# The last group's u remainders, normalizations and output banks in a graph attention kernel

### Which function is being tuned?

```python
z_l = h @ W_lang.T;  z_g = h @ W_grav.T;  v = h @ W_V.T
zn  = z_l / max(norm(z_l), EPS)
A_l = max(zn @ zn.T, 0) * not_eye
d2  = max(sq + sq.T - 2 * z_g @ z_g.T, 0)          # sq = row sums of z_g * z_g
A_g = exp(-d2 / (2 * sigma * sigma)) * not_eye
K   = w_l * row_stochastic(A_l * mask) + (1 - w_l) * row_stochastic(A_g * mask)
out = layernorm(x + (K @ v) @ W_O.T)               # over the 512 features
```

### What does the change do?

GpSimd no longer subtracts the last group's u remainders 1 to 3; VectorE does, out of the PSUM bank, in the order u 1 behind the distances, u 2 behind K, u 3 behind K's remainder, and ScalarE's copies of u for GpSimd go. Group A's variance and shift are no longer taken in two halves (tiles 0 and 1 while K is made, 2 and 3 later) but for four tiles at once, behind the residuals of A and the first of B_; so GpSimd's four normalizations of A all lie behind it. The last group's four output products go to the transposes' bank and ring banks 0 to 2. The five idle matrix products wait for u 0's remainder and write ring bank 0.

```diff
-        O_BANKS = {A: (o_bank, p_bank[0], p_bank[1], o_bank), B_: (ring[0], p_bank[0], p_bank[1], o_bank)}
+        O_BANKS = {A: (o_bank, p_bank[0], p_bank[1], o_bank), B_: (turn_bank, ring[0], ring[1], ring[2])}
...
             def normalize(t):
-                pool.wait_ge(shift_ready, A + 1 + t // 2)
+                pool.wait_ge(shift_ready, A + 1)
...
-            def last_u_lo(t):
-                pool.wait_ge(u_raw_done, t)
-                nc.gpsimd.tensor_tensor(u_lo[1][:, t, :], x_in[:, t, :], u_hi[1][:, t, :],
-                                        ALU.subtract).then_inc(u_lo_done, 1)
...
                 inverse_norms(B_)
-                last_u_lo(1)
-                last_u_lo(2)
-                inverse_deviations(A, 0, 2)
+                inverse_deviations(A)
                 normalize(0)
-                last_u_lo(3)
                 normalize(1)
-                inverse_deviations(A + 1, 2, 4)
-                inverse_deviations(A + 2, T, T + 1)
+                inverse_deviations(A + 1, T, T + 1)
                 normalize(2)
-                inverse_deviations(A + 3, T + 1, T + 2)
+                inverse_deviations(A + 2, T + 1, T + 2)
                 normalize(3)
-                inverse_deviations(A + 4, T + 2, T + 3)
-                inverse_deviations(A + 5, T + 3, T + 4)
+                inverse_deviations(A + 3, T + 2, T + 3)
+                inverse_deviations(A + 4, T + 3, T + 4)
...
-            def keep_u(t):
-                nc.scalar.copy(x_in[:, t, :], bank_of(B_, ("u", t), True)[:]).then_inc(u_raw_done, 1)
...
                 of_b("u", 1)
-                keep_u(1)
                 exponential(B_)
                 squares(A, 0, 1)
                 of_b("u", 2)
-                keep_u(2)
                 of_b("u", 3)
-                keep_u(3)
                 kernel_hi(B_)
...
                 distances(B_, after_b)
+                of_b("u", 1)
                 row_sums(B_, after_b)
-                layer_variance(T * A + 2, 0, 2)
                 row_scales(after_b)
-                layer_shift(A + 1, 0, 2)
                 scale_rows(after_b)
                 mix_kernels()
+                of_b("u", 2)
+                kernel_lo(B_)
+                of_b("u", 3)
                 add_residual(A, 0, 2, winding=True)
-                kernel_lo(B_)
                 add_residual(A, 0, 3, winding=True)
                 add_residual(B_, 1, 0, winding=True, at=T)
-                layer_variance(T * B_, 2, 4)
+                layer_variance(T * B_)
                 add_residual(B_, 1, 1, winding=True, at=T)
-                layer_shift(A + 2, 2, 4)
+                layer_shift(A + 1)
                 layer_variance(T * B_ + 1, T, T + 1)
                 add_residual(B_, 1, 2, winding=True, at=T)
-                layer_shift(A + 3, T, T + 1)
+                layer_shift(A + 2, T, T + 1)
...
-                    if g == A or t == 0:
-                        pe.wait_ge(ring_lo, uses_to(g, ("u", t), True))
-                    else:
-                        pe.wait_ge(u_lo_done, t)
+                    pe.wait_ge(ring_lo, uses_to(g, ("u", t), True))
...
-                    if g == B_:
-                        pe.wait_ge(o_added, T * A + t + 1)
...
-                pe.wait_ge(u_raw_done, 1)
+                pe.wait_ge(ring_lo, uses_to(B_, ("u", 0), True))
                 for _ in range(IDLE):
-                    nc.tensor.matmul(bank_of(B_, ("u", 1), True)[:], warm[:, 0:P], warm[:], start=True, stop=True)
+                    nc.tensor.matmul(ring[0][:], warm[:, 0:P], warm[:], start=True, stop=True)
```

More of the change, by code:

```diff
@@ L219, in graph_attention_kernel @@
         normed, pool_normed, dve_normed = sem("normed"), sem("pool_normed"), sem("dve_normed")
-        u_raw_done, u_lo_done = sem("u_raw_done"), sem("u_lo_done")
         Z, A, B_ = G - 3, G - 2, G - 1
@@ L654, in wind_down @@
                     squares(B_, 1, t, T)
-                normalize(1, 2, A + 5, T)
-                normalize(1, 3, A + 6, T)
+                normalize(1, 2, A + 4, T)
+                normalize(1, 3, A + 5, T)
             each_iteration(act, body, wind_down)
@@ L860, in normalize @@
             def normalize(t):
-                dve.wait_ge(shift_ready, A + 3 + t)
+                dve.wait_ge(shift_ready, A + 2 + t)
                 nc.vector.tensor_scalar(x_res[1][:, t, :], x_res[1][:, t, :], rstd[:, T + t:T + t + 1],
@@ L988, in wind_down @@
                 distances(B_, after_b)
+                of_b("u", 1)
                 row_sums(B_, after_b)
-                layer_variance(T * A + 2, 0, 2)
                 row_scales(after_b)
-                layer_shift(A + 1, 0, 2)
                 scale_rows(after_b)
                 mix_kernels()
+                of_b("u", 2)
+                kernel_lo(B_)
+                of_b("u", 3)
                 add_residual(A, 0, 2, winding=True)
-                kernel_lo(B_)
                 add_residual(A, 0, 3, winding=True)
                 add_residual(B_, 1, 0, winding=True, at=T)
-                layer_variance(T * B_, 2, 4)
+                layer_variance(T * B_)
                 add_residual(B_, 1, 1, winding=True, at=T)
-                layer_shift(A + 2, 2, 4)
+                layer_shift(A + 1)
                 layer_variance(T * B_ + 1, T, T + 1)
                 add_residual(B_, 1, 2, winding=True, at=T)
-                layer_shift(A + 3, T, T + 1)
+                layer_shift(A + 2, T, T + 1)
                 layer_variance(T * B_ + 2, T + 1, T + 2)
                 add_residual(B_, 1, 3, winding=True, at=T)
-                layer_shift(A + 4, T + 1, T + 2)
+                layer_shift(A + 3, T + 1, T + 2)
                 layer_variance(T * B_ + 3, T + 2, T + 3)
                 normalize(0)
-                layer_shift(A + 5, T + 2, T + 3)
+                layer_shift(A + 4, T + 2, T + 3)
                 layer_variance(T * B_ + 4, T + 3, T + 4)
                 normalize(1)
-                layer_shift(A + 6, T + 3, T + 4)
+                layer_shift(A + 5, T + 3, T + 4)
             each_iteration(dve, body, wind_down)
```

### Where does the old version spend its time?

One profiled execution on the slowest core, in us unless ns is written; L12 is line 12 of the kernel. 1 busy time (PEld: TensorE's weight loads), 2 busy tenths in 40 slices (PEclk: granted clock), 3 DMA queues, 4 the chain that ended last, 5 costly groups with the idle time before them and its releaser, 6 DMA issues.

```text
span 580.3 us, 9029 instructions
## 1 busy us (share of the span) xinstructions
PE 565.7 (97%) x2831; PEld 478.1 (82%) x2831; DVE 435.4 (75%) x994; ACT 343.5 (59%) x674; POOL 179.8 (31%) x188
## 2 busy tenths in 40 slices
PE   8999999999999999999999999999999999999974
PEld 7888888888888888888888888888888888878853
DVE  4734768787787779777777888778777978867785
ACT  5544456657665656667565665666565565755534
POOL 1121415060431505051331506042241506041253
PEclk9999999999999999999999999999999999999996
DMA  8970707335192735517182634608283632510223
GB/s 291 188 105 1 73 0 73 145 44 128 49 127 90 90 127 64 154 25 121 71 127 90 72 145 49 155 20 137 72 105 112 72 145 38 126 54 1 75 90 127
DMA packets 152246, 54.79 MB, mean 94 GB/s; under 512 B 133796, under 2 KB 133796, under 8 KB 152228
## 3 DMA queue, kind: packets, MB, share of 16 engines
q1 hardware_dynamic: 152064, 54.54, 45.9%
q10 hardware_dynamic: 164, 0.03, 0.0%
HBM read 37.78 MB, written 16.78 MB: 94 GB/s over the span
## 4 chain that ended last, share of the span: by engine, by line
PE 92%; DVE 3%; DMA 2%; ACT 1%; POOL 1%; issue 0%; SPq 0%; POOLq 0%; DVEq 0%
PE ring L1113 66%; PE p_banks L1028 12%; PE o_bank L1028 7%; PE turn_bank L1142 2%; PE turn_bank L1028 2%; PE ring L1050 1%; PE turn_bank L1154 1%; DMA scalars<-in_L_gnn_log_sigma_dram 1%; DMA x_res<-in_L_gnn_W_lang_dram 1%; POOL rstd L368 0%; DVE k_sb L830 0%; PE ring L1269 0%; DVE p_sb L755 0%; DVE x_res L844 0%; ACT p_sb L491 0%
## 5 line engine op out<-in xcount | busy, mean ns | idle before, releaser
L1113 PE MATMUL ring<-xt_hi,tri_lo 128*128 128x512 f32 x320 | 124.6, 389 | 0.0
L1113 PE MATMUL ring<-xt_hi,tri_hi 128*128 128x512 f32 x320 | 124.5, 389 | 0.0
L1113 PE MATMUL ring<-xt_pair,tri_hi 128*128 128x512 f32 x320 | 124.5, 389 | 0.0
L360 POOL TENSOR_TENSOR p_mix<-p_sb,p_far 64x256 f32<-64x256 f32 x64 | 46.9, 732 | 248.8 <-ACT p_far L498 246.3
L670 DVE TENSOR_TENSOR y_both<-ring,y_both 128x512 fp32r<-128x512 f32 x128 | 86.7, 689 | 41.5 <-ACT y_both L432 34.3
L348 POOL TENSOR_TENSOR xt_pair<-xt_raw,xt_hi 128x512 fp32r<-128x512 f32 x64 | 88.4, 1393 | 68.3 <-ACT xt_hi L468 66.2
L1113 PE MATMUL ring<-wvo_hi,xt_hi 128*128 128x512 f32 x256 | 102.7, 401 | 0.0
L1113 PE MATMUL ring<-wvo_hi,xt_pair 128*128 128x512 f32 x256 | 100.3, 392 | 0.0
L1113 PE MATMUL ring<-wvo_lo,xt_hi 128*128 128x512 f32 x256 | 100.2, 391 | 0.0
L432 ACT CAST y_both<-ring 128x512 fp32r<-128x512 f32 x128 | 73.3, 583 | 36.3 <-PE ring L1113 35.9
L432 ACT CAST u_hi<-ring 128x512 fp32r<-128x512 f32 x64 | 37.4, 584 | 82.7 <-PE ring L1113 82.6
(11 more groups left out here) (153 smaller groups left out, 821.6 us busy)
## 6 DMA issues: line engine op xcount, KB each, us to landing
x_in<-in_x_dram SPq DMA_DIRECT2D x64, 256.0 KB, 6.0
x_res<-in_x_dram SPq DMA_DIRECT2D x16, 1024.0 KB, 5.1
out_dram<-x_res SPq DMA_DIRECT2D x64, 256.0 KB, 2.0
x_res<-in_L_gnn_W_lang_dram SPq DMA_DIRECT2D x4, 256.0 KB, 3.9
x_in<-in_L_gnn_W_O_dram SPq DMA_DIRECT2D x4, 256.0 KB, 5.5
x_res<-in_L_gnn_W_grav_dram SPq DMA_DIRECT2D x4, 256.0 KB, 6.2
xt_raw<-in_L_gnn_W_V_dram SPq DMA_DIRECT2D x4, 256.0 KB, 6.7
mask<-in_adj_dram ACTq DMA_DIRECT2D x2, 16.0 KB, 5.5
```

What stands on the lines that cost most here:

```text
L360: nc.gpsimd.tensor_tensor(p_mix[rows, pair], p_sb[rows, pair, :, :, h, :], p_far[rows, pair], ALU.add).then_inc(mix_ready, 1)
L1113: done = nc.tensor.matmul(dst[:], lhs_t, rhs, start=m == 0, stop=m == len(terms) - 1)
```

### How fast was the old version?

| what | value |
|---|---|
| time, median of 3 (lowest, highest) | 581.86 us (581.64, 581.90) |
| the profiled execution's own time, its span | 582.06 us, 580.3 us |
| busy share: TensorE, VectorE, ScalarE, GpSimd | 97%, 75%, 59%, 31% |
| granted TensorE clock, mean of 555.0 to 561.8 us | 1.00 |
| the same, 561.8 to 565.4 us | 0.89 |
| the same, 565.4 to 571.3 us | 0.50 |
| the same, 571.3 to 581.0 us | 0.68 |
| share of TensorE's busy time in 561.8 to 565.4 us | 0.03 of 3.60 us |
| GpSimd's inverse deviations, four columns, mean of three in 440 to 545 us | 1130 ns |
| VectorE's residual additions (line 844), mean | 682 ns |

### What was predicted before the run?

TensorE bounds until about 561.8 us, then VectorE's making of K; the last output product comes about 6 us earlier, most is given back in the tail, leaving about 2.1 us: 579.8 us, range 578.7 to 581.0.

### Did it help?

The kernel needs nearly the same time, 0.29% less.

| | before | changed |
|---|---|---|
| median, lowest and highest of 11 runs each | 581.78 us (580.84, 582.20) | 580.12 us (579.62, 580.32) |
| ratio, 95% interval | | 0.9971 [0.9962, 0.9980] |
| the profiled execution: time, span | 582.06 us, 580.3 us | 579.65 us, 577.9 us |

The change makes the kernel faster by 1.7 us, 0.29%. The profiled pair lies 2.4 us apart: executions of one kernel spread over 0.7 us and more, so the medians give the size and the traces the places.

What follows compares the result with a forecast made beforehand.

Steps and rivals of the forecast that it cites:

- K's date: Making of K on VectorE: K at 561.9 us instead of 565.4, just as TensorE ends its u products.
- the clamp: VectorE operation in the making of K: should fall from 1.27 to 0.29 us, its usual duration.
- the additions: The two VectorE additions that form K: should fall from 2.28 to 0.84 us in all, their usual durations.
- two small waits on GpSimd, together about 1.7 us: In the making of K: these waits go, while one subtraction of 0.69 us enters ahead of the row sums.
- The hold-up: Making of K: with GpSimd's subtractions, first two normalizations and early shift out, clamp and additions take their usual durations.
- The clock: TensorE after K: clock should stay up, not average 0.50 from 565.4 to 571.3 us; last output product about 6 us earlier.
- Most of this is given back: Tail behind K: GpSimd's four normalizations, 0.77 us each, between inverse deviations; last normalization near 574.9 instead of 577.03 us.
- second limit: VectorE in the tail: two subtractions and the six residuals at 0.88 us each, until about 572 us.
- The other side: Tail: GpSimd's four normalizations slow to 1.1 us or more, clock falls; tail grows 2 to 3 us, 582.3 us; slower 0.06.

### Why was the prediction right?

The main cause of the 1.7 us is that VectorE makes K with GpSimd out of its way, so that TensorE no longer waits for K and, in the profiled execution, no longer falls to the half clock. K's transposes start 3.7 us earlier, right behind the last u product. The other half of the change gives a part of this back: with group A's normalizations put back where they were, and only the u remainders moved, the kernel took 578.79 us against 580.12 for the change and 581.78 for the kernel before. The prediction saw that this half costs time in the tail, but not that it costs more there than it brings.

The kernel before, with GpSimd's work beside the making of K (POOL is GpSimd, DVE VectorE; line 391 subtracts a u remainder, 385 normalizes, 821 is a small product for the row scales, 858 group A's shift):

```profile
556.38 1.34 POOL L391 TENSOR_TENSOR u_lo<-x_in,u_hi 128x512 fp32r<-128x512 f32 x1 [3.38 <-ACT x_in L574]
...
560.30 1.28 POOL L391 TENSOR_TENSOR u_lo<-x_in,u_hi 128x512 fp32r<-128x512 f32 x1 [2.57 <-ACT x_in L574]
...
560.68 0.93 DVE L821 TENSOR_TENSOR row_scale<-deg_inv,numer 128x8 f32<-128x8 f32 x1
...
562.34 0.16 DVE L858 TENSOR_TENSOR shift<-neg_mean,rstd 128x2 f32<-128x2 f32 x1 [0.73 <-POOL rstd L368]
...
562.61 1.14 POOL L385 TENSOR_SCALAR x_res<-x_res,rstd,shift 128x512 f32<-128x512 f32 x1 [0.37 <-DVE shift L858]
...
563.71 1.42 POOL L391 TENSOR_TENSOR u_lo<-x_in,u_hi 128x512 fp32r<-128x512 f32 x1
```

- **K's date.** The prediction put K at 561.9 us; its additions ended at 561.72. It took the clamp from 1.27 to 0.29 us (measured 0.30) and the additions from 2.28 to 0.84 us (0.85), by their usual durations elsewhere in the kernel. Of its "two small waits on GpSimd, together about 1.7 us" the lines above show one, the 0.73 us ahead of the shift; the other delay was the small product, which was held up too and took 0.93 us instead of 0.17.
- **The hold-up.** That these operations were held up by GpSimd's, and not by waiting for its results, was inference in the prediction. Three subtractions on GpSimd that nobody waits for bring it back: an addition of VectorE takes 1.33 us instead of 0.42, K comes 2.6 us later, and the kernel takes 582.95 us. The Trainium skill's page "SBUF — State Buffer", section "Who interferes with whom", states that VectorE and GpSimd share a pair of ports as an exclusive lock, which a VectorE instruction with two SBUF inputs contends for; the trace nearly agrees: that addition ended at 558.23 us, 0.29 us after the recorded end of GpSimd's subtraction, where a full wait for that end would make it 0.42. The small product and K's second addition in the kernel before also ended about 0.14 us sooner than such a wait would have them, so each ended by its own length and not at a fixed distance behind GpSimd.
- **The clock.** The prediction said that it should stay up. In the profiled execution it was 1.00 (2.4 GHz) through the output products, where it had been 0.50 (1.2 GHz) up to 571.3 us, and the last product started 5.9 us earlier (forecast: about 6). What the clock alone is worth the prediction did not price. With TensorE kept busy by 14 idle products while K was made, and nothing else changed, the kernel before took 580.73 us, 1.2 us less than the 581.96 measured beside it. So much of the measured gain could be had without an earlier K. That these 1.2 us come through the clock is shown for one profiled pair only. Of 32 further executions of the kernel before, nine had the profiled one's mean clock over the whole span (0.989 to 0.990) and took 581.75 to 582.01 us; the other 23 had 0.993 to 0.995 and took 581.30 to 582.23, hardly less. What the clock did in their last stretch no trace shows.
- **The tail.** "Most of this is given back" held: of 5.9 us at the last product 2.4 are left at the last normalization, which started at 574.62 us (forecast: 574.9). The four normalizations were priced at 0.77 us each and took 0.76; between 568.5 and 573.3 us the chain that ends last lies on GpSimd alone. The prediction let VectorE's residuals run to 572 us as a second limit, at 0.88 us each; they ended at 571.4, but at about 0.80 us each where nothing held them, and the last only after a wait of 1.32 us for GpSimd. GpSimd was the limit: with its normalizations cut to 8 of 512 columns the kernel took 578.52 us.
- **The other side.** The normalizations did not slow to 1.1 us beside VectorE, and in the profiled execution the clock did not fall before the products were done. In the tail VectorE adds a PSUM operand to one from SBUF: 0.68 us there, beside a normalization, as everywhere else.
- **The size.** 579.8 us was forecast and 580.12 measured, a gain of 1.7 us instead of 2.1. The profiled executions lie 2.4 us apart, a little more than the chain was forecast to give; the medians show less, because the profiled execution of the changed kernel (579.65 us) lies below its median and that of the kernel before (582.06 us) above. The spread of the changed kernel goes with the mean clock over the span: four of its executions, the profiled one among them, had 0.994 to 0.995 and took 579.62 to 579.79 us, seven had 0.992 to 0.993 and took 580.03 to 580.32. Where the clock was lower in those seven no trace shows, so whether it stayed up through their output products too is open.
- **What brought nothing.** With the output banks and their waits as before, the changed kernel took 579.85 us. Group A's residuals are done before the products would need their banks: in the changed kernel that of tile 2 ends at 564.98 us, and the product that would write its bank under the old assignment starts at 565.34.

That both halves gain alone (only the normalizations moved: 580.88 us) and gain less together follows from the same mechanism. With the u remainders on GpSimd, K is late anyway, and moving the normalizations away from it brings it 2.2 us earlier, with the clock at 1.00 in the trace. With the remainders on VectorE, GpSimd is nearly free beside K; two normalizations and their shift there delay K by 0.76 us, and in the tail they and the wider inverse deviation cost 1.73 us.

### What carries over to other kernels?

An operation that takes several times its usual duration with no wait in front of it may be held up by a neighbour: compare it with the same line elsewhere in the kernel, and look at what GpSimd was doing until the moment it ended. Before moving work of GpSimd from a stretch that is on the critical path to its end, price it in both places: here 0.76 us beside K against 1.73 us in the tail. An idle wait of TensorE ahead of a dependent chain can be paid twice, once as the wait and once as the half clock behind it; here 14 idle products in the wait bought 1.2 us back.

### What was not expected?

The hold-up depends on who starts first. With only the u remainders back on GpSimd, the third subtraction started 0.22 us behind the second addition of K, and the two additions took 0.85 us; in the kernel before they took 2.28 us. In the kernel before it also struck GpSimd: its first normalization took 1.14 us beside VectorE's scaling of the rows, and 0.76 in the changed tail. No view lists this as a wait; it stands only in the durations.

TensorE's idle stretch cost the clock in only one of the traces. While it stood 3.64 us without work in the kernel before, the clock fell to 0.50, and it stayed there until 571.3 us; with 2.58 us without work, in the run with extra GpSimd work beside K, it stayed at 1.00 and the five idle products ran at their full pace (1.41 us, against 2.48 us in the kernel before).
